# Moving four small pieces of work in a software-pipelined ViT block: the image variance sum, two pairs of row maxima, and ScalarE's copies of the FFN output

## What was changed

Five places are edited. On TensorE the variance sum goes from step 7 to step 11 of the second core, and VectorE reads it in step 15 instead of 12. On TensorE the second attention's maxima products 2 and 3 go ahead of the transposes of the FFN's input rows, instead of behind them. ScalarE copies the two images' FFN output after exponentials 3 and 7 of the first core instead of 2 and 3. No instruction is added or taken away.

```diff
@@ ScalarE
                 def beside_1(step):
-                    if B.c3 and step in (2, 3):
-                        ffn_output(B, step - 2)
+                    if B.c3 and step in (3, 7):
+                        ffn_output(B, step // 4)
...
                 elif B.c3:
-                    beside_1(2)
                     beside_1(3)
+                    beside_1(7)
@@ VectorE, embedded_images
-                if step == 12:
+                if step == 15:
                     k, count = B.job("var")
                     dve.wait_ge(full[k], count)
@@ TensorE, work_2
-                    if B.e and step == 7:
+                    if B.e and step == 11:
                         pe.wait_ge(e_done, i + 3)
                         image_sum(B, "var", lambda T: e_img[0:ROWS[T], T, :])
@@ TensorE, end of the body
                     rows_times(B, "v2", xT[1], weights, (1,))
+                    for_maxima(maxima_1, 2)
+                    for_maxima(maxima_1, 3)
                 if B.c2:
                     u = i - 1
                     transposed(B, "ft", xn2, lambda n: pe.wait_ge(xn_done[1], NT * u + n + 1))
                 if B.c1:
-                    for step in range(2, AHEAD - 1):
+                    for step in range(4, AHEAD - 1):
                         for_maxima(maxima_1, step)
```

## What the kernel has to compute

```python
tokens = concat(cls, einsum('npi,di->npd', patches, W_map) + b_map) + positions   # 197 x 192
mean, var = tokens.mean((-2, -1)), tokens.var((-2, -1))      # one pair for each image
x = (tokens - mean) / sqrt(var + eps) * ln_w + ln_b
h = tokens + softmax(q(x) @ k(x).T / sqrt(16)) @ v(x)        # 12 heads of 16
...
h = h + attn(layernorm(h)) @ w_proj + b_proj                 # 12 heads of 16
h = h + layernorm(ffn(layernorm(h))) * gamma + beta          # 192 -> 128 -> 192, then Wo
```

## The kernel as it stood

| | |
|---|---|
| median of three runs | 4499.99 us |
| profiled execution: its time, its span | 4494.87 us, 4493.1 us |
| TensorE: PE busy, PE weight loads | 4190.8 us (93%), 3036.1 us (68%) |
| VectorE, ScalarE, GpSimd busy | 2858.2 us (64%), 2498.7 us (56%), 2116.8 us (47%) |
| mean granted TensorE clock | 0.943 of full speed |
| DMA | 337.45 MB, queues busy 45.5% of the span |

### Its profile

One profiled execution on the slowest core, in us unless ns is written; L12 is line 12 of the kernel. 1 busy time (PEld: TensorE's weight loads), 2 busy tenths in 40 slices (PEclk: granted clock), 3 DMA queues, 4 the chain that ended last, 5 costly groups with the idle time before them and its releaser, 6 DMA issues.

```text
span 4493.1 us, 118697 instructions
## 1 busy us (share of the span) xinstructions
PE 4190.8 (93%) x37256; PEld 3036.1 (68%) x37256; DVE 2858.2 (64%) x8798; ACT 2498.7 (56%) x6081; POOL 2116.8 (47%) x2759
## 2 busy tenths in 40 slices
PE   6999999999999999999999999999999999999986
PEld 4666676667667666666766676676676666667663
DVE  3666666666666666666666666666666666666662
ACT  1455655555555555555555555555555565555554
POOL 3445444444544454454454444445444544544432
PEclk8999999999999999999999999999999999999997
DMA  4344454454445445445444544454454454444431
GB/s 97 77 78 78 79 75 78 74 76 82 74 72 84 76 66 86 80 65 82 74 76 77 75 79 74 74 84 74 70 85 77 65 84 76 71 80 75 77 53 26
DMA packets 384896, 337.45 MB, mean 75 GB/s; under 512 B 51792, under 2 KB 376528, under 8 KB 376528
## 3 DMA queue, kind: packets, MB, share of 16 engines
q1 hardware_dynamic: 384848, 336.83, 45.5%
HBM read 81.23 MB, written 19.37 MB: 22 GB/s over the span
## 4 chain that ended last, share of the span: by engine, by line
PE 73%; DVE 9%; ACT 8%; issue 7%; POOL 3%; SPq 1%; DVEq 0%; DMA 0%; ACTq 0%; POOLq 0%
PE av_bank L944 13%; PE work L1030 11%; PE work L929 10%; PE mx_bank L893 10%; PE work L988 7%; PE work L999 6%; PE work L955 5%; PE work L975 4%; ACT probs L511 3%; DVE maxes L653 3%; PE work L1010 2%; ACT xn L553 2%; PE work L1130 2%; PE work L1018 2%; POOL rstd L400 1%
## 5 line engine op out<-in xcount | busy, mean ns | idle before, releaser
L653 DVE TENSOR_REDUCE maxes<-mx_bank 128x2 f32<-128x394 f32 (+1 forms) x3072 | 1641.3, 560 | 969.6 <-PE mx_bank L893 955.4
L511 ACT ACTIVATE probs<-work 128x394 f32<-128x394 f32 (+1 forms) x3072 | 1349.6, 501 | 711.6 <-PE work L929 709.4
L893 PE MATMUL mx_bank<-stack_k,stack_q 96*128 96x197 bf16 (+1 forms) x6144 | 1065.7, 262 | 68.0 <-DVE maxes L653 39.5
L929 PE MATMUL work<-stack_q,stack_k 99*128 99x197 bf16 (+1 forms) x6144 | 1005.2, 261 | 41.4 <-ACT probs L511 32.7
L383 POOL TENSOR_TENSOR parts<-rest,ones 128x394 bf16<-128x394 f32 x384 | 323.5, 842 | 1220.3 <-DVE rest L696 1220.1
L893 PEld LDWEIGHTS mx_bank<-stack_k,stack_q 96*128 96x128 bf16 (+1 forms) x6144 | 568.8, 110 | 319.4 <-DVE maxes L653 183.0
L929 PEld LDWEIGHTS work<-stack_q,stack_k 99*128 99x128 bf16 (+1 forms) x6144 | 546.4, 109 | 342.5 <-ACT probs L511 195.6
L944 PE MATMUL av_bank<-probs,val 128*32 128x197 f32 x12288 | 738.9, 367 | 9.6 <-ACT probs L511 1.3
L1030 PE MATMUL work<-const,xin 128*128 128x192 f32 (+1 forms) x3072 | 546.0, 328 | 0.7 <-DVE down_b L643 0.7
L944 PEld LDWEIGHTS av_bank<-probs,val 128*32 128x32 f32 x12288 | 342.5, 117 | 240.6 <-ACT probs L511 78.1
L1030 PEld LDWEIGHTS work<-const,xin 128*128 128x128 f32 (+1 forms) x3072 | 457.7, 167 | 28.0 <-DVE down_b L643 1.2
(11 more groups left out here) (120 smaller groups left out, 5943.0 us busy)
## 6 DMA issues: line engine op xcount, KB each, us to landing
xin<-x_dram SPq DMA_DIRECT2D x64, 1182.0 KB, 5.2
stack_q<-parts SPq DMA_DIRECT2D x768, 98.5 KB, 3.6
stack_k<-parts SPq DMA_DIRECT2D x768, 98.5 KB, 4.9
stack_q<-parts SPq DMA_DIRECT2D x768, 49.2 KB, 4.4
stack_k<-parts SPq DMA_DIRECT2D x768, 49.2 KB, 2.4
out_dram<-res SPq DMA_DIRECT2D x64, 192.0 KB
out_dram<-res SPq DMA_DIRECT2D x64, 103.5 KB
const<-const_dram SPq DMA_DIRECT2D x1, 3683.0 KB, 12.0
```

The source lines that it names most:

```text
L511: nc.scalar.activation(probs[0:ROWS[T], q % 2, T, 2 * hp:2 * hp + 2, :], sc_bank[step % len(RING)][0:ROWS[T], 0:2 * S].rearrange("p (h s) ...
L653: nc.vector.tensor_reduce(maxes[0:ROWS[T], 2 * b + T, h:h + 2], mx_bank[step % 2][0:ROWS[T], 0:2 * S].rearrange("p (h s) -> p h s", h=2), ...
L893: last = nc.tensor.matmul(mx_bank[step % 2][0:ROWS[T], h * S:(h + 1) * S], part(stack_q[s], KS, h0 + h, b, COLS[T]), part(stack_k[s], KS, ...
L929: last = nc.tensor.matmul(sc_bank[step % len(RING)][0:ROWS[T], h * S:(h + 1) * S], part(stack_k[s], KM, h0 + h, b, COLS[T]), part(stack_q[ ...
```

## Measured

New time over old: 0.9259, so faster.

The changed kernel takes 4167.44 us, the median of four runs (4162.02 to 4169.78), against 4500.19 us for the kernel before in as many. The ratio is 0.9259, with a 95% interval of 0.9245 to 0.9274: 332.75 us or 7.4% less.

The account below looks back on a forecast made before the run. TensorE, busy 93% of the span, was taken to bound the kernel; 4.0 + 0.4 + 0.3 us gave about 4.7 us a body, 64 x 4.7 = 300 us, less some 20 for new waits: 4220 us, between 4150 and 4320.

Parts of the forecast that it names:

- The wait costs more than its length: Second core, step 7: besides TensorE's 1.36 us wait for e_img, about 6.5 us at half clock lose about 3.3 us of work.
- Four steps later e_img will be long ready: Second core: TensorE needs over 2 us for the four steps, and VectorE was only 1.4 us late with e_img.
- The term of 4.0 us for the variance: Second core, variance sum moved: up to 1.36 + 3.3 = 4.7 us less a body, taken as 4.0 for newly met waits.
- GpSimd loses nothing by the later reading: GpSimd's work behind the variance loses nothing, as VectorE reaches step 15 about when it reached step 12 before.
- The term of 0.4 us for the two pairs: Ahead of the FFN: the 0.49 us wait goes, and the product begins nearer 2045.8 than 2046.24, about 0.4 us a body.
- The term of 0.3 us for the copies: First core: spreading ScalarE's copies takes most of TensorE's 0.47 us wait for an exponential, 0.3 us a body.
- Some 20 us come back in new waits: Whole kernel: of the 300 us gained over 64 bodies, some 20 us were expected to be lost to new waits.
- The other side, that the clock falls at another hole instead: Clock falls elsewhere, such as ahead of the FFN product, 8 us instead of 6.5: about 4545 us; slower given 0.04.

## Looking back

### Why the prediction was right, and where its sum was off

**The main cause.** TensorE stood 1.36 us in nearly every body at the second core's step 7, waiting for e_img, and right behind that its clock was granted at half (1.2 instead of 2.4 GHz) for about 6.8 us. Moving the variance sum to step 11, alone, brought the kernel from 4500.56 to 4234.72 us, 265.8 us of the 332.75. With the sum left at its old place but the 1.36 us filled by two products of constants, the other edits in, the kernel took 4246.96 us at full clock, against 4374.25 us with the hole open. So it is TensorE's standing still that calls the low clock, not the place or the load. Of the 265.8 us the clock is some 170 to 186 us. The upper figure is 265.8 less the 79.5 us by which the kernel with the filled hole is slower than the changed one; but those two have the other edits in, and the 265.8 us were measured without them. The lower one counts the falls in the trace before: 58 long ones at 2.92 us and a short one.

**The wait costs more than its length: right.** The prediction priced the fall as 6.5 us at half speed, 3.3 us of work a body. Bodies with and without a fall in the trace before are 68.26 and 65.34 us long, so it is 2.92 us. The half clock lasts a little longer than was assumed, 6.8 us, but the same products took 6.70 us at half clock (2016.16 to 2022.86 us) and 3.80 us at full clock (316.98 to 320.78 us): 1.76 times as long, not twice. The Trainium skill ("TensorE: Matmul & The Clock Gate", section "What's actually happening") says that the array's clock is let through in full or at half, by how busy TensorE has lately been; the stretches of 1.00 and 0.50 here agree.

**Four steps later e_img will be long ready: right.** The sum at step 11 has no wait in any of the 39 bodies between 1000 and 3500 us. Its new place costs one wait of 0.16 us for maxima.

**The term of 4.0 us for the variance: nearly right, in part by luck.** It measured 265.8 / 64 = 4.15 us. The prediction added 1.36 us for the wait and 3.3 us for the clock and took 0.7 us off for waits that TensorE would newly meet at full speed. In a steady body of the traces the move brought 68.27 - 63.94 = 4.3 us: 2.92 us for the clock, and 1.4 us for the wait, its whole length. So the clock was priced 0.4 us too high, and next to nothing of the discount came true (the one new wait is 0.16 us); the two errors cancel in part. Over 64 bodies it is 4.15 and not 4.3 us, because some of the early bodies had no fall to lose, or a short one.

**GpSimd loses nothing by the later reading: right.** Its power of the variance starts 10.19 us behind the core's first scores, 10.32 us before.

**The term of 0.4 us for the two pairs: too small.** The prediction let the FFN's product begin when its second input half is copied. It starts earlier: its first half needs only the first copy. In the changed kernel it starts at 2022.87 us, while the second copy runs from 2022.62 for 0.48 us. The pairs measured 42.0 us, 0.66 us a body. Seen from TensorE's waits it is the same sum: besides the 0.49 us for maxima, a wait of 0.16 us for the rows to transpose is gone, which the prediction left out. TensorE in the kernel before:

```profile
2044.15 1.07 PE L975 MATMUL work<-const,xn 128*128 128x128 f32 x6 [0.16 <-ACT xn L553]
```

**The term of 0.3 us for the copies: a little small.** The wait for an exponential shrank by only 0.21 us (0.47 to 0.26 us), yet the copies brought 25.3 us, 0.40 us a body. The rest was a gap of about 0.2 us just ahead, between a maxima and a score product (0.40 us apart before, 0.18 us after), that no row names as a wait. ScalarE makes the second pair of copies where it used to stand 0.55 us waiting for TensorE.

**Some 20 us come back in new waits: wrong.** This step, together with the two small terms, makes the 53 us between 4220 and 4167 us. The three terms were 4.0 + 0.4 + 0.3 = 4.7 us a body; they measured 4.15 + 0.66 + 0.40 = 5.2 us, 64 x 5.2 = 333 us, and nothing beyond that came back. The 0.5 us too little a body are 33 us, and the 20 us the rest.

**The other side, that the clock falls at another hole instead: did not happen.** With the variance moved alone, the holes of 0.49 and 0.47 us stayed, and the clock was 1.00 from 1000 to 3500 us.

### What to carry to other kernels

Where the granted clock drops at the same place in each turn of a loop, look at TensorE's idle time just ahead of it and price both: here 1.36 us of waiting cost about 4.15 us a body. Hang a product that needs a slow chain of another engine a few steps behind the end of that chain. Where it can't be moved, a few products of constants in the hole can pay, even though they are more work (here 127.3 us of 4374).

### What the runs showed of the hardware that was not expected

- The same wait of 1.36 us is not always followed by a fall. In the kernel before, the two bodies whose variance sums start at 316.98 and 382.32 us ran at full clock. Every later body, with the same instructions around the wait, had a fall.
- Behind this wait the low stretches come in two lengths, about 3.4 and 6.8 us, and the length goes with the moment at which the clock falls. With the variance sum put back and the other edits in, the 25 stretches that began at most 0.37 us after the start of the sum lasted 6.8 us, and the 36 that began 0.73 to 1.52 us after it, with TensorE busy again, lasted 3.4 us; the wait was 1.35 or 1.36 us in all of these bodies. In the kernel before, the low stretch began within 0.2 us of the start of the sum in each of the last 56 bodies with such a sum, and all 56 were long.
- So shortening the body by 1.15 us elsewhere brought more than 1.15 us a body: it also left only 25 long stretches where there had been 58, and 36 short ones. With the hole in place the other two edits together are worth 126 us (4500.56 - 4374.25), without it 67.3 us (4234.72 - 4167.44). The Trainium skill ("TensorE: Matmul & The Clock Gate", section "What's actually happening") says that the stretches over which activity is judged run free of the kernel. That fits a fall whose moment drifts against the wait from body to body, as it does here. No run moved the wait in time and left all else alone, so this is read from a trace and not tested, and what spared the two early bodies stays open.
